# A readiness planner for the feed-forward items of a scan kernel, with unrolled loops and products kept in PSUM

## Chip, cores, metric

One core of one Trainium2 chip. The metric is the device time of one execution in microseconds: the median of three runs, 334.46 (333.77 to 335.0).

## What is computed

The kernel first integrates an ODE over 32 time steps for 32 batch rows of 256 channels, by the classical four-stage Runge-Kutta rule; then every resulting q goes as a token through a mixture-of-experts feed-forward, which is added to the input x.

```
def derivative(q, p, drive):
    dq = q - q**3 / 3 - p + drive + tanh(q) @ coupling.T + bias
    dp = 0.08 * (q + 0.7 - 0.8 * p)
# 32 steps: four derivatives each, then q, p = clip(q + ..., -20, 20), clip(p + ..., -20, 20)
tokens = all q, (32 * 32, 256)
shared = silu(tokens @ ws_gate) * (tokens @ ws_up) @ ws_down           # 512 columns
topw, topi = top_k(softmax(tokens @ router_w), 4); topw /= sum(topw)   # 32 experts
routed = sum over experts of combine * (silu(tokens @ w_gate[e]) * (tokens @ w_up[e])) @ w_down[e]   # 96 columns each
out = x + shared + routed
```

## The kernel before

**Stages and chunks.** The scan is a serial chain: 32 steps of four stages, 128 stages. Four steps make a chunk of 16 stages, whose 4 x 32 = 128 tokens then fill the partitions of one feed-forward. So there are 8 chunks (`NC`), and while the scan computes chunk c, the feed-forward of chunk c-1 (and the late part of c-2) is woven in between. In a stage ScalarE takes tanh twice (`th_hi` in fp16, L521; `th` in fp32, L522) and the square (L525), GpSimd subtracts them to `th_lo` (L436), TensorE multiplies by the coupling matrix in a group of twelve small matmuls (`couple`, L881 to L887: four per half need `th_hi` alone, then it waits for `th_lo`), VectorE makes the cubic (L664) and `base` (L684) and then y (L692, or `q_raw`/`q_new` at the end of a step, L695 and L700), from which the next stage's tanh starts.

**Feed-forward.** 3584 hidden columns are cut in 7 groups of 512 (`NG`, `GC`). fp32 accuracy comes from splitting operands into an fp16 high and low part, so gate and up are six matmuls of 512 columns each per group (`project`, L894), into two gate banks and three up banks of PSUM (`up_bank`: two in turn, the third for the last group). Then silu on ScalarE (L581), the products silu * up * weight on VectorE into the SBUF buffer `hid` (L774, 4 to 6 pieces by expert), the high part on ScalarE (L588), the low part on VectorE in two halves (L784), a transposing DMA on SyncE's queue (`turn`, L394), and four down units of two matmuls (L931, L933). At the end VectorE adds part and x (`finish`, L790, L793) and SyncE sends four DMAs (L388).

**Weights.** 15 loads (`ORDER`) go from HBM to staging buffers; each is split in two pieces of 768 (or 512) columns, high on ScalarE (L572) and low on VectorE (L714), in chunks 0 to 2, at stages written out by hand (`HIGH_AT`, `LOW_AT`). The next load into a buffer waits for its pieces.

**Order of the work.** The place of every gate, up and down unit among the 16 + 16 stages of a chunk is the table `MATRIX`, filled by counting columns; downs stand six blocks behind (`DOWN_LAG`). ScalarE's and VectorE's items are put by `place` in the first stage with room. VectorE takes items up to `EARLY` columns ahead of the cubic, the rest between base and y. The table is the same for each chunk. Chunks 0 to 2 and the tail are written out, chunks 3 to 7 are one loop (`Fori`) on each engine; GpSimd's loop begins at chunk 1. Tokens are gathered step by step in `q_hi` and `q_lo` (L554, L468) and copied to `tok_hi` and `tok_lo` at a chunk's end (L561, L564), for which TensorE waits at its first gate matmul. On SyncE all loads but the last stand ahead of the first transpose.

## Time and profile before

| | us | share of span |
|---|---|---|
| median of three runs | 334.46 | |
| profiled execution | 333.99 | |
| its span, first to last instruction | 332.1 | |
| TensorE busy | 285.8 | 86% |
| VectorE busy | 260.4 | 78% |
| ScalarE busy | 227.9 | 69% |
| GpSimd busy | 149.2 | 45% |

TensorE's granted clock is 1.00 throughout, which is 2.4 GHz. Some 1.9 us of the execution lie around the span. Busy time of TensorE is modelled and overlaps, so distances between starts say more. Times in views of the timeline are counted from the start of the span. In rows, PE is TensorE, PEld its weight loads, DVE VectorE, ACT ScalarE, POOL GpSimd, SPq SyncE's queue.

### The profile page before, as it was taken

What the parts mean: (1) busy time and instruction counts of PE and PEld (TensorE: products, weight loads), DVE (VectorE), ACT (ScalarE), POOL (GpSimd) and SP (SyncE); (2) the same over time, 40 slices, a digit from 0 to 9 for tenths busy, and PEclk for the clock granted to TensorE, in tenths of its full rate; (3) what the DMA queues carried; (4) which work ended last, traced back from release to release, by engine and by line L of the source; (5) the groups of instructions that cost most, each with busy time, mean ns of one, the idle gap of its engine ahead of it and who ended that gap; (6) DMA issues with size and microseconds to landing.
All of it is one profiled execution on the core that took longest, in us unless ns stands there. A gap on an engine that the chain in (4) does not pass through costs nothing.

```text
span 332.1 us, 9698 instructions
## 1 busy us (share of the span) xinstructions
PE 285.8 (86%) x2711; PEld 159.7 (48%) x2711; DVE 260.4 (78%) x1137; ACT 227.9 (69%) x1022; POOL 149.2 (45%) x364
## 2 busy tenths in 40 slices
PE   2335486779889998999999999999999999999994
PEld 1223243345445554555455545555555555554552
DVE  1677779999889878889788888888888888886461
ACT  5779978787777686777677777776777758653220
POOL 3666536464435454555455445544554445410000
PEclk9999999999999999999999999999999999999999
DMA  5998870411822644133313242323331223272352
GB/s 153 248 241 192 253 234 23 128 32 38 156 39 50 42 82 64 34 68 71 71 32 63 47 80 46 63 47 63 63 63 40 55 50 64 44 101 59 63 103 58
DMA packets 83325, 28.42 MB, mean 86 GB/s; under 512 B 76866, under 2 KB 82788, under 8 KB 83300
## 3 DMA queue, kind: packets, MB, share of 16 engines
q1 hardware_dynamic: 83300, 28.13, 41.8%
q8 instruction: 11, 0.18, 0.2%
q14 instruction: 14, 0.11, 0.1%
HBM read 12.39 MB, written 1.05 MB: 40 GB/s over the span
## 4 chain that ended last, share of the span: by engine, by line
PE 41%; DVE 23%; ACT 13%; issue 13%; POOL 6%; DVEq 1%; SPq 1%; DMA 1%; POOLq 0%; ACTq 0%
PE ps_up L894 11%; PE ps_gate L894 10%; PE ps_out L931 9%; DVE hid L774 6%; PE ps_out L933 4%; DVE hid L784 3%; POOL th_lo L436 3%; DVE y L692 2%; PE ps_scan L886 2%; DVE base L684 2%; ACT th_hi L521 2%; ACT y_by L528 2%; ACT th L522 2%; DVE ps_cube L664 1%; ACT wd L572 1%
## 5 line engine op out<-in xcount | busy, mean ns | idle before, releaser
L436 POOL TENSOR_TENSOR th_lo<-th,th_hi 128x64 f16<-128x64 f32 x128 | 46.8, 366 | 92.4 <-ACT th L522 92.4
L774 DVE SCALAR_TENSOR_TENSOR hid<-ps_up,comb,silu 128x96 f32<-128x96 f32 (+2 forms) x288 | 71.1, 297 | 8.0 <-issue 3.3
L931 PE MATMUL ps_out<-wd,hidT 128*128 128x512 f16 x224 | 76.9, 378 | 0.0
L886 PE MATMUL ps_scan<-th_lo,coup_hi 128*128 128x32 f16 x256 | 43.4, 182 | 21.3 <-POOL th_lo L436 20.4
L933 PE MATMUL ps_out<-wd,hidT 128*128 128x256 f16 x224 | 60.9, 272 | 0.0
L881 PE MATMUL ps_scan<-th_hi,coup_hi 128*128 128x32 f16 x256 | 45.3, 182 | 13.9 <-ACT th_hi L521 13.4
L784 DVE TENSOR_TENSOR hid<-hid 128x256 f16<-128x256 f32 x112 | 53.1, 485 | 3.5 <-ACT hid L588 2.2
L521 ACT ACTIVATE th_hi<-y 128x64 f16<-128x64 f32 x96 | 24.2, 252 | 46.1 <-DVE y L692 45.2
L882 PE MATMUL ps_scan<-th_hi,coup_hi 128*128 128x32 f16 x256 | 44.3, 178 | 0.0
L884 PE MATMUL ps_scan<-th_hi,coup_lo 128*128 128x32 f16 x256 | 44.3, 178 | 0.0
L883 PE MATMUL ps_scan<-th_hi,coup_lo 128*128 128x32 f16 x256 | 44.3, 178 | 0.0
L894 PE MATMUL ps_gate<-wg_hi,tok_hi 128*128 128x512 f16 x112 | 42.9, 383 | 1.5 <-ACT tok_lo L564 1.0
L881 PEld LDWEIGHTS ps_scan<-th_hi,coup_hi 128*128 128x128 f16 x256 | 25.7, 101 | 37.2 <-ACT th_hi L521 26.8
L894 PE MATMUL ps_up<-wu_hi,tok_hi 128*128 128x512 f16 x112 | 42.9, 383 | 0.0
L894 PE MATMUL ps_gate<-wg_lo,tok_hi 128*128 128x512 f16 x112 | 42.9, 383 | 0.0
L894 PE MATMUL ps_up<-wu_lo,tok_hi 128*128 128x512 f16 x112 | 42.8, 382 | 0.0
L894 PE MATMUL ps_gate<-wg_hi,tok_lo 128*128 128x512 f16 x112 | 42.8, 382 | 0.0
L581 ACT ACTIVATE silu<-ps_gate 128x512 f32<-128x512 f32 x56 | 32.5, 580 | 15.0 <-PE ps_gate L894 15.0
L894 PE MATMUL ps_up<-wu_hi,tok_lo 128*128 128x512 f16 x112 | 42.7, 381 | 0.0
L887 PE MATMUL ps_scan<-th_lo,coup_hi 128*128 128x32 f16 x256 | 42.2, 178 | 0.0
L886 PEld LDWEIGHTS ps_scan<-th_lo,coup_hi 128*128 128x128 f16 x256 | 24.7, 97 | 27.3 <-POOL th_lo L436 25.9
L588 ACT ACTIVATE hid<-hid 128x512 f16<-128x512 f32 x56 | 34.4, 615 | 3.8 <-DVE hid L774 3.7
(106 smaller groups left out, 712.8 us busy)
## 6 DMA issues: line engine op xcount, KB each, us to landing
stage_g<-in_L_ffn_w_gate_dram SPq DMA_DIRECT2D x8, 384.0 KB, 5.8
stage_u<-in_L_ffn_w_up_dram SPq DMA_DIRECT2D x8, 384.0 KB, 6.5
stage_d<-in_L_ffn_w_down_dram SPq DMA_DIRECT2D x4, 768.0 KB, 6.8
out_dram<-x_tok SPq DMA_DIRECT2D x32, 32.0 KB, 1.6
x_tok<-in_x_dram SPq DMA_DIRECT2D x4, 224.0 KB, 6.3
hidT<-hid SPq DMA_TRANSPOSE x56, 3.1
stage_g<-in_L_ffn_ws_gate_dram SPq DMA_DIRECT2D x2, 256.0 KB, 3.4
stage_u<-in_L_ffn_ws_up_dram SPq DMA_DIRECT2D x2, 256.0 KB, 3.0
```

The costliest lines, as they stand in the source:

```text
L436: tt(th_lo[:, :, :], th[:, :, :], th_hi[:, :, :], sub).then_inc(th_lo_ok, 1)
L774: last = stt(out=hid[:, g % HS, a:b], in0=up_bank(g)[:, a:b], scalar=CSCALE if e is None else comb[:, e:e + 1], in1=silu_slot(g)[:, a:b], ...
L784: tt(hid16[:, g, 1, half], hid[:, g % HS, half], hid16[:, g, 0, half], ALU.subtract).then_inc(hlo_ok, 1)
L881: mm(acc, coup_hi[:, 0, to], th_hi[:, 0, :], start=True, stop=False)
L882: mm(acc, coup_hi[:, 1, to], th_hi[:, 1, :], start=False, stop=False)
L883: mm(acc, coup_lo[:, 0, to], th_hi[:, 0, :], start=False, stop=False)
L884: mm(acc, coup_lo[:, 1, to], th_hi[:, 1, :], start=False, stop=False)
L886: mm(acc, coup_hi[:, 0, to], th_lo[:, 0, :], start=False, stop=False)
L887: last = mm(acc, coup_hi[:, 1, to], th_lo[:, 1, :], start=False, stop=True)
L894: return mm(ps[:, :], tok[:, n, :], w[:, n, g * GC:(g + 1) * GC], start=(i == 0), stop=(i == 3 * NH - 1))
L931: mm(ps_out[:, :], hidT[:, g, i, :], wd[:, tile, :, :].rearrange("p a h -> p (a h)"), start=(g == 0 and i == 0), stop=False, skip_group_ch ...
L933: last = mm(ps_out[:, H:2 * H], hidT[:, g, GT + i, :], wd[:, tile, 0, :], start=False, stop=final, skip_group_check=True)
```

## The change

- A function `plan` is run when the program is built. Going through all 128 stages and what follows, it keeps a clock for VectorE, ScalarE and TensorE with a cost for every item, and in each stage gives each engine the most urgent item that is ready, until the stage's budget is full. It writes four lists per stage (VectorE ahead of the cubic, VectorE between base and y, ScalarE, TensorE) and SyncE's order of loads, transposes and sends. It replaces `MATRIX`, `place`, `HIGH_AT` and `LOW_AT`. Its stage lengths, costs and margins are constants.
- All loops are written out.
- Products are written over the up values in PSUM; `hid` is gone. The high and low parts read from there, the low part in one instruction of 512 columns. The three up banks go round over all groups, and an up unit waits for the low part three groups before.
- `tok_hi` and `tok_lo` have three slots and are written directly; the copies are gone.
- Weight loads are split in four pieces instead of two (60 in all); VectorE makes the high part of five of them.
- `comb` has two slots, `silu` three.

```diff
-HS = 4
+PIECES = 2 * NH
+NGS = 2
+LOWS = 1
...
-        tok_hi = sb("tok_hi", [P, NH, SPC * B], F16)
-        tok_lo = sb("tok_lo", [P, NH, SPC * B], F16)
+        tok_hi = sb("tok_hi", [P, 3, NH, SPC, B], F16)
+        tok_lo = sb("tok_lo", [P, 3, NH, SPC, B], F16)
...
-        silu = sb("silu", [P, 4, GC])
-        hid = sb("hid", [P, HS, GC])
+        silu = sb("silu", [P, 3, GC])
...
-        comb = sb("comb", [P, E])
+        comb = sb("comb", [P, 2, E])
...
-        def up_bank(g):
-            return ps_up[g % 2 if g < NG - 1 else 2]
+        def up_bank(n):
+            return ps_up[n % 3]
...
+        def needed_by(piece):
+            u, kind = ORDER[piece // PIECES]
+            return 1.5 * u + (DOWN_LATER if kind == DOWN else 0) - SPLIT_LEAD
+        def plan():
+            length = [LENGTHS[min(T // STG, len(LENGTHS) - 1)] + LENGTH_BY_K[T % 4] for T in range(NC * STG)]
+            length += [2.0] * (2 * STG)
...
+            def heads(engine):
...
+                if engine == "tensor":
...
+                        if kind == "up" and n >= 3:
+                            ready = max(ready, end_of("low", n - 3, 1))
+                        out.append((n, 0.2155, ready, (kind, f, g, i % (3 * NH))))
...
+                        ready = end_of("low", n, 1) + 3.3
...
+                        out.append((n + DOWN_AGE, 0.324, ready, ("down", f, g, i)))
+                elif engine == "scalar":
...
+                        out.append((needed_by(p), 0.08 + 0.00088 * piece_width(p), landing(p // PIECES), ("hi", p)))
...
+                        out.append((n, 0.48, ready, ("silu", n)))
...
+                        out.append((n + 0.2, 0.52, ready, ("high", n)))
+                else:
...
+                        out.append((n, 0.125 + 0.0011 * (b - a), ready, ("product", n, j)))
...
+                        out.append((n + LOW_AGE, 0.34 if LOWS == 2 else 0.61, end_of("high", n), ("low", n, j)))
...
+                return sorted(out)
...
+            def fill(engine, out, begin, end, spare):
+                clock[engine] = max(clock[engine], begin)
+                while True:
+                    for _, cost, ready, item in heads(engine):
+                        start = max(clock[engine], ready)
+                        if ready <= clock[engine] + PATIENCE[engine] and start + cost <= end + spare:
+                            break
+                    else:
+                        return
+                    clock[engine] = start + cost
+                    take(engine, item, clock[engine])
+                    out.append(item)
+            t = 7.3
+            for T, span in enumerate(length):
...
+                if scan:
+                    fill("vector", stage[EARLY], t + (0.40, 0.14, 0.14, 0.65)[k], t + SQUARE_AT, SPARE[0])
+                    clock["vector"] = max(clock["vector"], t + SQUARE_AT) + 0.42
+                    free = t + (1.43, 1.14, 0.99, 1.40)[k]
+                    fill("scalar", stage[ONACT], free, t + span + 0.26, SPARE[1])
+                    fill("vector", stage[LATE], t + SQUARE_AT + 0.42, t + span, SPARE[2])
+                    fill("tensor", stage[ONPE], t + 1.1, t + span + COUPLE_AT, SPARE[3])
+                    clock["tensor"] = max(clock["tensor"], t + span + COUPLE_AT) + 0.31
...
+        LENGTHS, LENGTH_BY_K = [1.834, 2.243, 2.163, 2.086], [0.221, -0.0, -0.069, -0.14]
+        ON_VECTOR = [21, 22, 51, 54, 59]
...
+        STAGES, SYNC = plan()
...
                 if u >= depth:
 
-                    sp.wait_ge(w_hi_ok, split_count(u - depth, kind))
                     sp.wait_ge(w_lo_ok, split_count(u - depth, kind))
...
+            for kind, n, g in SYNC:
+                if kind == "load":
+                    load(n)
+                elif kind == "turn":
+                    turn(n, g)
+                else:
+                    send(n)
...
-            with pool.Fori(1, NC) as c:
+            for c in range(1, NC):
                 chunk(c)
...
-                nc.scalar.activation(tok_hi[:, :, :], q_hi[:, :, :, :].rearrange("p n s b -> p n (s b)"), ACT.Copy)\
-                    .then_inc(tok_ok, 1)
...
+                nc.scalar.activation(tok_hi[:, c % 3, :, s, :], q_new[:, :, s, :], ACT.Copy).then_inc(qhi_ok, 1)
...
-                nc.scalar.activation(hid16[:, g, 0, :], hid[:, g % HS, :], ACT.Copy).then_inc(hhi_ok, 1)
+                nc.scalar.activation(hid16[:, g, 0, :], up_bank(NG * f + g)[:, :], ACT.Copy).then_inc(hhi_ok, 1)
...
+                if piece in ON_VECTOR:
...
+                    ts(hi, src, WSCALE, None, ALU.mult).then_inc(w_hi_here, 1)
...
-                last = stt(out=hid[:, g % HS, a:b], in0=up_bank(g)[:, a:b],
-                           scalar=CSCALE if e is None else comb[:, e:e + 1], in1=silu_slot(g)[:, a:b],
+                last = stt(out=up_bank(n)[:, a:b], in0=up_bank(n)[:, a:b],
+                           scalar=CSCALE if e is None else comb[:, f % 2, e:e + 1], in1=silu_slot(n)[:, a:b],
                            op0=ALU.mult, op1=ALU.mult)
...
-                half = slice(j * GC // 2, (j + 1) * GC // 2)
-                tt(hid16[:, g, 1, half], hid[:, g % HS, half], hid16[:, g, 0, half], ALU.subtract).then_inc(hlo_ok, 1)
+                part_of = slice(j * GC // LOWS, (j + 1) * GC // LOWS)
+                tt(hid16[:, g, 1, part_of], up_bank(NG * f + g)[:, part_of], hid16[:, g, 0, part_of], ALU.subtract)\
+                    .then_inc(hlo_ok, 1)
...
+                ffn_work(STAGES[T][0])
+                if scan:
+                    before_coupling(c, s, k)
+                ffn_work(STAGES[T][1])
+                if scan:
+                    after_coupling(c, s, k)
...
-                            pe.wait_ge(tok_ok, 2 * (f + 1))
+                            pe.wait_ge(qhi_ok, SPC * (f + 1))
+                            pe.wait_ge(qlo_ok, SPC * (f + 1))
...
-                        if 2 <= g < NG - 1:
-                            pe.wait_ge(hid_ok, n - 1)
-                        elif g < 2 and not first(f):
-                            pe.wait_ge(hid_ok, n - 2)
-                    last = project(up_bank(g), wu_hi, wu_lo, g, i)
+                        if n >= 3:
+                            pe.wait_ge(hlo_ok, LOWS * (n - 2))
+                    last = project(up_bank(n), wu_hi, wu_lo, f, g, i)
...
-            with pe.Fori(3, NC) as c:
-                chunk(c, True, True)
...
+                for kind, f, g, i in STAGES[T][3]:
+                    unit(f, kind, g, i)
```

In `plan`, `take` notes when an item ends, `landing` when a load has landed; `PATIENCE`, `SPARE`, `COUPLE_AT`, `SQUARE_AT`, `DOWN_AGE` and `LOW_AGE` are constants.

## Rows read from the trace of the kernel before

**Rows 1.** Stretches: window, length; busy (count) of PE, PEld, DVE, ACT, POOL; clock; DMA

```profile
5.34:40.85 35.51, 15.04 (x208) 9.23 (x208) 23.47 (x82) 29.88 (x136) 21.31 (x45) 1.00 1.08 241
...
40.85:79.63 38.78, 30.15 (x286) 15.17 (x287) 34.45 (x138) 31.47 (x131) 20.00 (x45) 1.00 0.31 90
...
79.63:118.65 39.02, 34.79 (x338) 19.42 (x337) 34.94 (x146) 28.62 (x128) 19.69 (x44) 1.00 0.47 77
...
187.95:222.58 34.63, 33.63 (x337) 19.13 (x336) 29.50 (x139) 25.02 (x122) 17.29 (x44) 1.00 0.30 57
...
291.80:332.06 40.26, 36.04 (x195) 18.90 (x193) 20.24 (x83) 10.59 (x20) 0.48 (x1) 1.00 0.42 74
```

**Rows 2.** Timeline of TensorE, two places of a loop turn: start, us, engine, line, operation

```profile
198.97 0.38 PE L931 MATMUL ps_out<-wd,hidT 128*128 128x512 f16 x1
...
199.30 0.38 PE L931 MATMUL ps_out<-wd,hidT 128*128 128x512 f16 x1
...
217.11 0.18 PE L881 MATMUL ps_scan<-th_hi,coup_hi 128*128 128x32 f16 x1
...
217.41 0.38 PE L894 MATMUL ps_up<-wu_lo,tok_hi 128*128 128x512 f16 x1
...
217.62 0.38 PE L894 MATMUL ps_up<-wu_hi,tok_lo 128*128 128x512 f16 x1
```

**Rows 3.** Waits, one loop turn: who waited <- for whom: us in total, times, longest

```profile
PEld ps_scan L886 <- POOL th_lo L436: 1.2, 3, 0.5
...
PE ps_scan L886 <- POOL th_lo L436: 0.8, 2, 0.4
```

**Rows 4.** Timeline of the tail: last up matmul, last high part, last matmul

```profile
319.66 0.38 PE L894 MATMUL ps_up<-wu_hi,tok_lo 128*128 128x512 f16 x1
...
321.06 0.63 ACT L588 ACTIVATE hid<-hid 128x512 f16<-128x512 f32 x1 [1.16 <-DVE hid L774]
...
327.57 0.27 PE L933 MATMUL ps_out<-wd,hidT 128*128 128x256 f16 x1
```

**Rows 5.** Timeline of ScalarE in chunk 0: starts of two stages

```profile
9.12 0.26 ACT L521 ACTIVATE th_hi<-y 128x64 f16<-128x64 f32 x1 [1.44 <-DVE y L692]
...
10.74 0.24 ACT L521 ACTIVATE th_hi<-y 128x64 f16<-128x64 f32 x1
```

**Rows 6.** Timeline of VectorE in chunk 0; in brackets the idle time before

```profile
13.25 0.95 DVE L714 SCALAR_TENSOR_TENSOR wg_lo<-stage_g,wg_hi 128x768 f16<-128x768 f32 x1
...
14.11 0.23 DVE L664 SCALAR_TENSOR_TENSOR ps_cube<-ps_cube,y 128x64 f32<-128x64 f32 x1
...
15.73 0.23 DVE L664 SCALAR_TENSOR_TENSOR ps_cube<-ps_cube,q_new 128x64 f32<-128x64 f32 x1 [0.35 <-ACT ps_cube L525]
...
16.59 0.22 DVE L692 SCALAR_TENSOR_TENSOR y<-ps_scan,base 128x64 f32<-128x64 f32 x1 [0.37 <-PE ps_scan L887]
```

**Rows 7.** Timeline of GpSimd in chunk 0

```profile
13.29 1.08 POOL L436 TENSOR_TENSOR th_lo<-th,th_hi 128x64 f16<-128x64 f32 x1 [1.01 <-ACT th L522]
...
15.73 0.30 POOL L436 TENSOR_TENSOR th_lo<-th,th_hi 128x64 f16<-128x64 f32 x1
```

**Rows 8.** VectorE groups: chunks 0 to 2, whole span, tail: busy, mean ns | idle

```profile
L784 DVE TENSOR_TENSOR hid<-hid 128x256 f16<-128x256 f32 x22 | 10.7, 510 | 1.2 <-ACT hid L588 1.2
...
L648 DVE SCALAR_TENSOR_TENSOR coup_lo<-ps_gate,coup_hi 128x512 f16<-128x512 f32 x1 | 0.7, 692 | 0.0
...
L784 DVE TENSOR_TENSOR hid<-hid 128x256 f16<-128x256 f32 x20 | 7.7, 418 | 1.1 <-ACT hid L588 1.0
```

**Rows 9.** Waits of SyncE's queue

```profile
SPq L363 <- DVE wd L714: 27.3, 2, 14.2
```

**Rows 10.** DMA issues: count, median us from issue to landing

```profile
hidT<-hid SPq DMA_TRANSPOSE x56, 3.1
```

**Rows 11.** Timeline of one group: first up matmul, end of its low part

```profile
212.40 0.38 PE L894 MATMUL ps_up<-wu_hi,tok_hi 128*128 128x512 f16 x1
...
223.96 0.84 DVE L784 TENSOR_TENSOR hid<-hid 128x256 f16<-128x256 f32 x1
```

More of the change, by code:

```diff
@@ L313, in build @@
-        EARLY = 600
-        def vector_columns(item):
-            kind, g, j = item
-            return {"route": 100, "product": 200, "low": 320, "finish": 320}[kind]
-        def place(table, load, room, item, columns, slot):
-            while load[slot % STG] + columns > room:
-                slot += 1
-            load[slot % STG] += columns
-            table[slot].append(item)
-            return slot
-        at = after("down", NG - 1)
-        for j in range(2):
-            at = place(VECTOR, vector_load, VECTOR_ROOM, ("finish", 0, j), H + 60, at)
@@ L330, in build, with piece_width @@
-        for g in range(NG):
-            at = place(SCALAR, scalar_load, SCALAR_ROOM if g < NG - 1 else 2 * SCALAR_ROOM, ("silu", g, 0), GC,
-                       min(after("gate", g), STG - 1))
-            at = max(at, after("up", g) + 1)
-            for j, (_, a, b) in enumerate(segments(g)):
-                at = place(VECTOR, vector_load, VECTOR_ROOM, ("product", g, j), b - a + 100, at)
-            at = place(SCALAR, scalar_load, SCALAR_ROOM, ("high", g, 0), GC, at + 1)
-            for j in range(2):
-                at = place(VECTOR, vector_load, VECTOR_ROOM, ("low", g, j), GC // 2 + 60, at + 1 - j)
-            assert at < before("down", g)
+        def piece_width(piece):
+            return (UW if ORDER[piece // PIECES][0] < NU - 1 else SI) // 2
@@ L839, in _ @@
[L839 to L846 removed]
+                        hidden_low(*divmod(n, NG), *j)
+                    else:
+                        finish(n, *j)
```

462 lines of the change are left out of this document (236 added, 226 removed).

## The prediction

> **What bounds the kernel now.** I read the trace in this order: busy time by stretch, the distances between matmuls, TensorE's waits, the end, and then the start. The stretches [rows 1] are chunk 0, chunks 1 and 2, one turn of the loop (chunks 3 to 7 are alike, 34.6 us each) and the tail after the last scan stage. The reader should see that no engine is full over the whole span, and that the limit changes: in chunks 1 and 2 VectorE is busy 89% (34.94 of 39.02 us in chunk 2) and TensorE waits; in a loop turn VectorE has 5 us free and TensorE 1.
>
> TensorE's modelled busy time overlaps, so I price it by start-to-start distances [rows 2]: a gate or up matmul takes 0.215 us (217.41 to 217.62), a coupling of twelve matmuls 0.30 (217.11 to 217.41), a down unit 0.33 (two matmuls, 198.97 to 199.30), 0.325 over several. A chunk's feed-forward is 84 x 0.215 + 28 x 0.325 = 27.2 us; its scan work is 16 x 0.30 + 0.4 for logits = 5.2. So a loop turn holds 32.4 us of matmuls in 34.6: TensorE bounds it, with 2.2 us idle. Those 2.2 are mostly waits inside the coupling for `th_lo` [rows 3], whose wait is shown partly under the weight loads.
>
> All TensorE work after chunk 0 is 8 x 27.2 + 7 x 4.8 + 8 x 0.4 = 254.4 us. The span is then 40.85 (end of chunk 0) + 254.4 + TensorE's idle time + 4.5 from the last matmul to the end [rows 4] = 332.05, so idle is 32.3. By the matmul counts [rows 1], less 196 a chunk for couplings and logits, chunk 1 holds 90 feed-forward matmuls (24.2 us of work with the scan's, 14.6 idle), chunk 2 holds 142 (32.7, 6.3 idle); five loop turns have 11; the tail has almost none. No order removes the 254.4. The change can only move the end of chunk 0 and shrink the 32.3.
>
> **Chunk 0.** A clean stage takes 1.62 us (tanh at 9.12 and at 10.74 [rows 5]); with the ends of steps, which have a few instructions more, I take 1.68 as the mean. From 9.12 to 40.85 fifteen stages take 31.7, so 6.5 more than clean ones. The rows show why: a whole weight piece of 768 columns runs on VectorE where the cubic should start, which waits for it until 14.11, and the `th_lo` subtraction on GpSimd beside it takes 1.08 us instead of 0.30 [rows 6, 7]. The change makes 60 half pieces of 30. A piece occupies 0.86 us (13.25 to 14.11), a half one a little over half, say 0.46; ahead of the next cubic VectorE idles 0.35 [rows 6], so a half sticks out by some 0.12. Eleven whole pieces now cost 0.6 each; 22 halves would cost 2.6 in all. Gain 3.85 (bounds 0 and 6.5): chunk 0 ends at 37.0.
>
> **Chunks 1 and 2** go by VectorE. Its busy time in chunks 0 to 2 is 23.47 + 34.45 + 34.94 = 92.9 us [rows 1]. Thirty more pieces add 0.06 each, 1.8. Five high parts move from ScalarE to VectorE: no row shows that form; it costs over 0, and less than a low half piece, so up to 2.3; I take 1.8, near the upper end, as it streams the same columns. Two low halves of a group (22 in 10.7 us, so 0.97 for two) become one of 512 columns out of PSUM. The nearest row is the one subtraction that reads 512 columns from PSUM, 692 ns [rows 8], so I save 0.28 x 14 groups = 3.9; bounds: nothing saved, and 0.33 (two of 510 less 692). Products now written to PSUM are priced at no change: 64 columns into PSUM take 0.23 us and into SBUF 0.22 [rows 6]; at 0.01 times 40 a chunk it would be 0.4 us of an engine with room. Sum 92.6. At chunk 2's share of 0.895 that is 103.4 us, so chunk 2 ends at 108.8 (now 118.65).
>
> From 37.0 to 108.8 are 71.8 us. In them TensorE can do the scan work of two chunks (10.4) and the feed-forward of tokens 0 and 1 but for the downs of the last two or three groups (54.4 - 3.3): idle 10.3 instead of 20.9. This needs downs to come when ready. Now all but the last load stand ahead of every transpose in SyncE's queue, and two of these waits take 27.3 us [rows 9]; afterwards loads, transposes (3.1 us from issue to landing [rows 10]) and sends are merged by planned time. Each load still waits for its buffer's low parts, and whatever stands behind it waits too: a late split would hold up a transpose, and then downs.
>
> **Loop turns.** The fixed table puts a block's downs six blocks behind and gives stages uneven amounts; in some, products and lows ahead of y delay it and TensorE runs dry in the next coupling. The planner fills VectorE only to the y of each stage and TensorE evenly. On average 27.2/16 = 1.7 us of units stand between couplings, more than a clean stage needs to bring `th_lo` back. I halve the idle time to 1.1 a chunk (bounds 0.3 and 2.2): 5.5 for five. The two copies a chunk into `tok_hi` and `tok_lo` and the loop's branches are costed at nothing: TensorE has other units meanwhile, and its idle time in the loop is accounted for by `th_lo` [rows 3]. The tail is already straight code and issues matmul after matmul, so fetching is bounded near zero on that side.
>
> **Tail.** The last up matmul starts at 319.66; after its products the high part starts at 321.06 [rows 4]. With 0.63 for it, 0.69 for the low part and 3.1 for the transpose, the last group's downs could start 5.8 us after TensorE has issued that up. One to two groups of earlier downs (1.3 each) fill part. Now downs six groups behind cover it wholly; this cover goes, and 4.0 us of idle time appears (3.2 to 4.5). The downs of the chunk before that now fill the tail are done earlier, in the idle time of chunks 1 and 2, which is counted there.
>
> **Sum:** 37.0 + 254.4 + 10.3 + 5.5 + 4.0 + 4.5 = 315.7 of span, 16.35 less. The profiled execution took 333.99, so 317.6; it lies 0.5 under the median of 334.46, so as a median **318 us**.
>
> **Rivals.**
> (a) The gap only changes place in the loop. VectorE serves products, lows and y in one order, and each instruction taken ahead of y is still ahead of y. Then loop turns keep 2.2 idle and only the ends gain: 318 + 5.5 = 323.5. For it: VectorE is busy 85% there. Against it: it has 5 us free a turn.
> (b) The low part saves nothing. If reading PSUM makes one instruction of 512 columns as long as the two halves together, 3.9 us stay on VectorE in chunks 0 to 2, chunk 2 ends 3.9/0.895 = 4.4 later, and the time is 322. Against it: 692 ns [rows 8] out of PSUM. For it: in the tail, where GpSimd rests, a half takes 418 ns, not 510 [rows 8], so part of today's price is not the low part's own. The Trainium skill (VectorE: DVE Perf Modes, The TRN2 errata) speaks for this rival: it puts a VectorE instruction's fixed cost at 120 cycles from PSUM and 58 from SBUF, at 0.96 GHz, which makes 658 ns for one of 512 from PSUM and 654 for two of 256 from SBUF, an estimate by that page. The trace's 692 is near the first of these, and its 510 is far above the half of the second.
> (c) Nearly full. VectorE reaches 0.92 in chunks 0 to 2 (chunk 2 ends at 106.0, 7.5 idle), loop turns keep 0.6, the tail 3.2: 37.0 + 254.4 + 7.5 + 3.0 + 3.2 + 4.5 = 309.6, or 312 as a median. For it: the finer pieces; against: 89% is the most VectorE does in a chunk now.
> (d) Slower: the PSUM bank becomes the bound. Now an up bank is free after its products; then it is held until the low part has read it, and three banks serve all groups. The same path now, from the first up to the low part's end, takes 12.4 us [rows 11]; three banks then allow a group every 4.13, under the 4.8 that TensorE needs. If ScalarE's high or VectorE's low slips by two stages, 4.3 us, the hold is 16.7, a group 5.57, a loop turn 39.0 instead of 33.5: 318 + 27 = 345. It ends above today's time from a hold of 15.8 us. The up at TensorE's head also stops the coupling behind it.
> (e) Nothing in sum: the finer pieces and the merged SyncE queue cost as much as the planner wins: 334.
>
> **Chances.** Forecast 0.44, (a) 0.18, (b) 0.08, (c) 0.16, (d) 0.09, (e) 0.05. A measurement of this kernel can tell about 0.5% from no change. Forecast, (a), (b) and (c) are all faster: 0.86; within 0.5%: 0.05; slower: 0.09. The range takes in (c) and, above (a), the upper bound of chunk 0 or of the low part (3.9 to 4.4) with some margin: 311 to 329; (d) and (e) are left out.
>
> **What would show it.** Right: chunk 0 ends near 37 us, chunk 2 near 109, loop turns take about 33.5, low parts about 0.69 us each, TensorE idles some 4 us before the last downs. Wrong: chunks 1 and 2 as long as now with VectorE under 85%, loop turns of 34.6 or more, an up matmul waiting for the low part (rival d), or a transpose standing behind a load on SyncE.

## Result, and the profile after

| | before | after |
|---|---|---|
| median, us | 334.73 (333.77 to 335.05) | 331.97 (331.28 to 332.15) |
| profiled execution, us | 333.99 | 332.04 |
| its span, us | 332.1 | 330.3 |

The ratio is 0.992 (0.989 to 0.994). The forecast was 318, with 311 to 329 as its range: the sign is right, the size is not, by 14 us. Rival (e), nothing in sum, with its 334 lies nearest.

The stretches of the changed kernel, columns as in [rows 1]: chunks 0, 1, 2, one turn (chunk 4) and the tail.

```profile
5.51:41.05 35.54, 14.86 (x208) 9.10 (x206) 26.56 (x97) 32.00 (x150) 21.20 (x45) 1.00 1.12 257
41.05:80.88 39.83, 32.84 (x306) 17.88 (x307) 36.39 (x147) 32.18 (x141) 20.28 (x45) 0.91 0.38 98
80.88:119.15 38.27, 35.34 (x344) 19.29 (x342) 33.34 (x147) 26.41 (x125) 16.99 (x44) 1.00 0.38 57
...
152.20:187.14 34.94, 33.09 (x337) 18.77 (x336) 27.47 (x129) 24.18 (x119) 16.57 (x45) 1.00 0.30 58
...
290.54:330.26 39.72, 32.15 (x169) 16.04 (x167) 19.06 (x70) 9.50 (x18) 0.31 (x1) 1.00 0.34 67
```

Against [rows 1], chunk 0 is as long as before, with 3.1 us more of VectorE and 15 instructions more in it; chunks 1 and 2 together are as long as before (78.1 for 77.8), though 26 matmuls more are done in them; the tail has 26 fewer and is only 0.5 shorter. The clock of chunk 1 is 0.91. Three waits of the whole run have grown: the kernel before waits 0.2 us in all for a transpose, and 4.4 for `tz`, a step of the router on ScalarE (who waited <- for whom: us, times, longest):

```profile
PEld ps_out L981 <- DMA hidT<-hid: 14.3, 14, 2.3
...
PE ps_out L981 <- DMA hidT<-hid: 7.9, 7, 1.9
...
DVE ez_den L819 <- ACT tz L683: 7.8, 7, 1.1
```

TensorE now stands at the first down matmul of a group, its weight load ahead of it, until the transpose has landed. Why the transposes are late is seen on the timelines (VectorE's low part, SyncE's queue, TensorE's first down) and in the DMA view of two windows, 115 to 122 us and 212 to 215.5 us (queues that fetch instructions: packets, MB, share; then transposes, count, median us to landing):

```profile
269.02 1.23 SPq L499 DMA_TRANSPOSE hidT<-hid  x1
270.30 1.97 SPq L493 DMA_DIRECT2D out_dram<-x_tok  x4
...
270.88 0.68 DVE L859 TENSOR_TENSOR hid<-ps_up,hid 128x512 f16<-128x512 f32 x1
...
272.37 10.25 SPq L499 DMA_TRANSPOSE hidT<-hid  x3
...
276.94 0.39 PE L981 MATMUL ps_out<-wd,hidT 128*128 128x512 f16 x1 [1.50 <-DMA hidT<-hid]
```

```profile
q8 instruction: 1, 0.02, 1.1%
q14 instruction: 1, 0.01, 0.3%
...
hidT<-hid SPq DMA_TRANSPOSE x2, 4.6
...
hidT<-hid SPq DMA_TRANSPOSE x1, 3.0
```

In chunks 4 to 7 the second group's transpose is issued 0.8 to 1.9 us after its low part, while the issuing of the four sends holds SyncE. And seven transposes behind 115 us land after 3.4 to 4.9 us instead of 3.05; into each of them a fetch of instructions falls. Others land in time although a fetch falls into them: one issued at 183.67, with a fetch of 16 KB from 183.81 on, takes 3.02. The code of the loops was fetched once; written out, it is fetched all through the run.

The clock, in chunk 1 (busy PE, PEld, DVE, ACT, POOL; clock, DMA), and first matmuls of down units in that stretch and behind it on TensorE's timeline:

```profile
70.00:72.00 2.00, 0.66 (x12) 0.46 (x12) 1.93 (x9) 1.90 (x11) 1.40 (x3) 0.80 0.00 0
72.00:74.00 2.00, 0.49 (x11) 0.39 (x12) 2.00 (x7) 1.72 (x9) 1.52 (x4) 0.50 0.00 0
74.00:76.00 2.00, 2.00 (x15) 0.99 (x12) 2.00 (x7) 1.74 (x8) 0.67 (x2) 0.50 0.07 12
```

```profile
74.63 0.63 PE L981 MATMUL ps_out<-wd,hidT 128*128 128x512 f16 x1
...
75.27 0.63 PE L981 MATMUL ps_out<-wd,hidT 128*128 128x512 f16 x1
...
78.32 0.38 PE L981 MATMUL ps_out<-wd,hidT 128*128 128x512 f16 x1
...
78.64 0.38 PE L981 MATMUL ps_out<-wd,hidT 128*128 128x512 f16 x1
```

From 68 to 74 us TensorE had only couplings; the granted clock fell to 0.5, which is 1.2 GHz, and a down unit then takes 0.64 us, not 0.32. Stage 30 (the fifteenth of chunk 1) takes 3.46 us. The head of chunk 1 shows the same level, although the view prints 1.00 there (its gate and up matmuls on the timeline):

```profile
46.55 0.63 PE L946 MATMUL ps_gate<-wg_lo,tok_hi 128*128 128x512 f16 x1
46.98 0.55 PE L946 MATMUL ps_gate<-wg_hi,tok_lo 128*128 128x512 f16 x1
47.37 0.38 PE L946 MATMUL ps_up<-wu_hi,tok_hi 128*128 128x512 f16 x1
47.59 0.38 PE L946 MATMUL ps_up<-wu_lo,tok_hi 128*128 128x512 f16 x1
```

The first matmuls of 512 columns stand 0.43 us apart, those from 47.37 on 0.215. The trace has no record of the clock before 47.3 us, so 1.00 ahead of that is not a measured clock; the six gate matmuls at the head of the chunk take 1.2 us more for it.

Prices in chunk 0, first the changed kernel's, then those of the kernel before (line, shape, count; busy, mean ns):

```profile
L664 ACT ACTIVATE wg_hi<-stage_g 128x384 f16<-128x384 f32 x16 | 7.7, 519 | 1.3 <-DMA stage_g<-in_L_ffn_w_gate_dram 1.3
...
L792 DVE SCALAR_TENSOR_TENSOR wg_lo<-stage_g,wg_hi 128x384 f16<-128x384 f32 x13 | 6.9, 558 | 0.4 <-ACT wg_hi L664 0.4
```

```profile
L572 ACT ACTIVATE wg_hi<-stage_g 128x768 f16<-128x768 f32 x6 | 4.9, 830 | 0.0
...
L714 DVE SCALAR_TENSOR_TENSOR wg_lo<-stage_g,wg_hi 128x768 f16<-128x768 f32 x6 | 5.8, 959 | 0.5 <-ACT wg_hi L572 0.5
```

By these durations two halves cost VectorE 0.16 us more than a whole piece and ScalarE 0.21 more. But an instruction's end overlaps the next one's start, as VectorE's timeline shows, so the price is the distance of starts:

```profile
19.56 1.02 DVE L792 SCALAR_TENSOR_TENSOR wg_lo<-stage_g,wg_hi 128x384 f16<-128x384 f32 x2
20.49 0.23 DVE L736 SCALAR_TENSOR_TENSOR ps_cube<-ps_cube,y 128x64 f32<-128x64 f32 x1
...
22.31 0.55 DVE L792 SCALAR_TENSOR_TENSOR wg_lo<-stage_g,wg_hi 128x384 f16<-128x384 f32 x1
22.78 0.22 DVE L736 SCALAR_TENSOR_TENSOR ps_cube<-ps_cube,y 128x64 f32<-128x64 f32 x1
```

A half takes 0.47 us of VectorE, where a whole piece took 0.87, and 0.41 of ScalarE, where a whole one took 0.73 (medians in chunk 0). At 20.49 the cubic starts behind two halves, 0.93 us after the first of them.

### The profile page after: what moved, and what is told of

Its sections match the earlier page's. It is cut to its first block, busy times and chain, and to the rows that moved or that the text cites. A ratio compares the mean times of both kernels' runs of the same rounds, so it can differ in the third digit from the quotient of the medians.

```text
span 330.3 us, 8848 instructions
## 1 busy us (share of the span) xinstructions
PE 282.8 (86%) x2711; PEld 157.8 (48%) x2711; DVE 254.7 (77%) x1116; ACT 223.0 (68%) x1031; POOL 142.9 (43%) x364
## 4 chain that ended last, share of the span: by engine, by line
PE 43%; DVE 23%; DMA 10%; ACT 9%; issue 7%; SPq 4%; POOL 2%; DVEq 0%; ACTq 0%; POOLq 0%
PE ps_gate L946 11%; PE ps_up L946 11%; PE ps_out L981 9%; DMA hidT<-hid 9%; DVE ps_up L849 6%; PE ps_out L983 5%; DVE hid L859 3%; SPq L493 2%; DVE y L764 2%; DVE ps_cube L736 2%; DMA stage_g<-in_L_ffn_w_gate_dram 1%; PE ps_scan L938 1%; POOL th_lo L540 1%; ACT wg_hi L664 1%; DVE base L756 1%
## 5 line engine op out<-in xcount | busy, mean ns | idle before, releaser
L981 PE MATMUL ps_out<-wd,hidT 128*128 128x512 f16 x224 | 79.6, 384 | 8.7 <-DMA hidT<-hid 7.9
L540 POOL TENSOR_TENSOR th_lo<-th,th_hi 128x64 f16<-128x64 f32 x128 | 43.5, 340 | 98.3 <-ACT th L625 97.7
L849 DVE SCALAR_TENSOR_TENSOR ps_up<-ps_up,comb,silu 128x96 f32<-128x96 f32 (+2 forms) x288 | 72.6, 305 | 8.8 <-PE ps_up L946 8.6
L983 PE MATMUL ps_out<-wd,hidT 128*128 128x256 f16 x224 | 61.7, 275 | 0.0
L933 PE MATMUL ps_scan<-th_hi,coup_hi 128*128 128x32 f16 x256 | 44.1, 181 | 16.0 <-ACT th_hi L624 14.4
L934 PE MATMUL ps_scan<-th_hi,coup_hi 128*128 128x32 f16 x256 | 43.2, 178 | 0.0
L935 PE MATMUL ps_scan<-th_hi,coup_lo 128*128 128x32 f16 x256 | 43.2, 178 | 0.0
L936 PE MATMUL ps_scan<-th_hi,coup_lo 128*128 128x32 f16 x256 | 43.2, 178 | 0.0
L946 PE MATMUL ps_gate<-wg_hi,tok_lo 128*128 128x512 f16 x112 | 42.8, 382 | 0.0
L679 ACT ACTIVATE hid<-ps_up 128x512 f16<-128x512 f32 x56 | 32.4, 580 | 12.9 <-DVE ps_up L849 12.9
L859 DVE TENSOR_TENSOR hid<-ps_up,hid 128x512 f16<-128x512 f32 x56 | 38.2, 683 | 3.5 <-ACT hid L679 3.3
L981 PEld LDWEIGHTS ps_out<-wd,hidT 128*128 128x128 f16 x224 | 21.9, 98 | 35.0 <-DMA hidT<-hid 14.3
```

The source lines that it names most:

```text
L540: tt(th_lo[:, :, :], th[:, :, :], th_hi[:, :, :], sub).then_inc(th_lo_ok, 1)
L849: last = stt(out=up_bank(n)[:, a:b], in0=up_bank(n)[:, a:b], scalar=CSCALE if e is None else comb[:, f % 2, e:e + 1], in1=silu_slot(n)[:, ...
L859: tt(hid16[:, g, 1, part_of], up_bank(NG * f + g)[:, part_of], hid16[:, g, 0, part_of], ALU.subtract)\
L933: mm(acc, coup_hi[:, 0, to], th_hi[:, 0, :], start=True, stop=False)
L934: mm(acc, coup_hi[:, 1, to], th_hi[:, 1, :], start=False, stop=False)
L935: mm(acc, coup_lo[:, 0, to], th_hi[:, 0, :], start=False, stop=False)
```

## Experiments

Idle time of TensorE below is what the distance between two matmul starts has beyond the price of [rows 2], summed; twelve repeated matmuls (2.6 us), where a kernel has them, are counted as idle. Each kernel's median stands with its ratio to the kernel before run beside it (333.9 to 334.3), and is read against the changed kernel's 331.97. Beside that one the kernel before took 334.73, so between two sets of runs a difference below 1 us says little.

### Waits of the downs, and the clock

**Sends moved back in SyncE's order.**

```diff
+            for i in range(len(order) - 1):
+                if order[i][0] == "send" and order[i + 1][0] == "turn":
+                    order[i], order[i + 1] = order[i + 1], order[i]
```

> The changed kernel, with one edit: where SyncE's order had a chunk's four sends directly ahead of a transpose, the two change places. Theory (in-order queues without slack): in chunks 3 to 7 TensorE stands 4.5 us at the first down matmul of a group for its transpose, and in the second group of each chunk that transpose was issued 0.8 to 2.15 us after its low part because sends stood ahead. Then these transposes issue 0.03 us after the low part, the waits for the transpose in chunks 3 to 7 fall from 4.5 to some 2.5 us, and the time is 329.5 to 331 instead of 332.0. Rival (the sends cost nothing, the waits come from slow landings alone, which coincide with instruction fetches): issue delays go away but the waits stay over 4 us and the time is 331.5 to 332.5. The rest of the waits, under either, stands where a fetch of 16 KB falls into a transpose.

328.97 (ratio to before 0.984, 0.981 to 0.988): 3.0 less. But the edit does another thing than the expectation says. The swap repeats as the loop goes on, so a chunk's sends move behind every transpose that follows, up to where the next chunk's sends stood. In chunks 4 to 7 four sends still stand between the first and the second group's transpose, one chunk older (SyncE, this run):

```profile
268.49 1.23 SPq L503 DMA_TRANSPOSE hidT<-hid  x1
269.77 1.96 SPq L497 DMA_DIRECT2D out_dram<-x_tok  x4
271.83 14.23 SPq L503 DMA_TRANSPOSE hidT<-hid  x4
```

There the second group's transpose still issues 0.8 to 2.0 us after its low part, and idle time in chunks 3 to 7 only went from 8.7 to 8.0; what sends behind these transposes would give was not measured. The rest came in chunks 1 and 2 (1.2, half of it a shorter stretch at the lower clock, which no send explains) and in the tail (0.8), where two transposes that had issued 2.15 and 0.83 us late now issue at once. Fetches still meet transposes.

**TensorE kept busy.**

```diff
+                if T in (27, 28):
+                    pe.wait_ge(silu_ok, 5)
+                    for _ in range(6):
+                        mm(ps_gate[0][:, :], ...,
+                           start=True, stop=True)
```

> The changed kernel, with twelve matmuls more that repeat work into a free gate bank, six each behind the couplings of stages 27 and 28, where TensorE has no unit for some 1.4 us each while the granted clock falls. Theory (the clock): the granted clock stays 1.00 through chunk 1 (now 0.5 between 72 and 78 us), a down unit there takes 0.33 us instead of 0.64, stage 30 takes some 1.6 us less than 3.46, and as VectorE idles in that stage (1.56 to 3.21 us after its start) nothing else takes the time: 330.0 to 330.8 instead of 332.0. Rival (chunk 1 goes by VectorE): the clock stays up but chunk 2 begins no more than 0.4 us earlier and the time is 331.6 to 332.3.

330.16 (0.986, 0.984 to 0.989; executions from 329.0 to 332.5). Two of the windows above:

```profile
72.00:74.00 2.00, 1.43 (x10) 0.48 (x8) 2.00 (x7) 1.72 (x9) 1.52 (x4) 1.00 0.04 8
74.00:76.00 2.00, 1.96 (x19) 1.21 (x20) 2.00 (x7) 1.86 (x8) 0.67 (x2) 1.00 0.00 0
```

The clock stays at 1.00, stage 30 takes 2.19 us and chunk 1 38.59: so far the theory is shown. What it is worth at the end is less sure: the profiled execution is the slowest of the four (332.52), and there the 1.0 us by which chunk 2 ends earlier is lost again in chunks 3 to 7, with more waits for transposes. With the sends moved as well:

> The changed kernel with sends behind the transposes and the repeated matmuls of stages 27 and 28, without the later downs. Theory (the two losses are separate): stage 30 falls from 2.94 us (with the sends moved) to 2.19, the rest stays, so 328.0 to 328.6, against 329.0 with the sends alone. Rival (what one stage gives back, the next takes): 328.8 to 329.3.

328.88 (0.984, 0.983 to 0.986). The two edits don't add: stage 30 is 2.19 us, but transposes are waited for longer in chunks 3 to 7 (idle time 9.2).

**And a longer reckoning for transposes.**

The sends and the repeated matmuls stay as in the run above.

```diff
-                        ready = end_of("low", n, 1) + 3.3
+                        ready = end_of("low", n, 1) + 4.6
```

> The changed kernel with three edits: sends behind the transposes (as in the run with that alone, 329.0), the repeated matmuls in stages 27 and 28 (alone 330.2), and the planner reckoning 4.6 us from a low part to its transpose's landing instead of 3.3. Theory (three separate losses that add): waits for the transpose in chunks 2 to 7 fall from 6.7 us to under 1.5, the clock is 1.00 in chunk 1, and the time is 325 to 327. Rival (later downs only push waits elsewhere, to couplings or the end): the waits for transposes go but the time is that of the two other edits, 327.2 or more.

329.01 (0.984, 0.982 to 0.986). No down waits in chunks 3 to 7 any more, and yet idle time there is 8.3: ahead of downs it fell from 4.5 to nothing, and ahead of couplings it rose from 4.1 to 8.0, so it only changed its place, as rival (a) of the prediction had it. The third stage of chunk 5 shows one way (VectorE's timeline):

```profile
190.61 0.19 DVE L823 TENSOR_SCALAR ez_den<-tz 128x32 f32<-128x32 f32 x1 [1.12 <-ACT tz L687]
...
191.33 0.49 DVE L853 SCALAR_TENSOR_TENSOR ps_up<-ps_up,silu 128x128 f32<-128x128 f32 x2
191.73 0.22 DVE L740 SCALAR_TENSOR_TENSOR ps_cube<-ps_cube,y 128x64 f32<-128x64 f32 x1
```

A step of the router (`ez_den`) waits 1.12 us for ScalarE ahead of the cubic, then two products run, and the cubic starts 2.2 us after its tanh.

### Chunk 0

**Drive on VectorE**: fourteen ScalarE instructions of stages 8 to 14 become `tensor_scalar` on VectorE behind y.

> The changed kernel, with the fourteen drive instructions of chunk 0 (0.36 us each, in stages 8 to 14) on VectorE, behind y, instead of on ScalarE. Theory (ScalarE is the limit in chunk 0: busy 32.0 of 35.5 us, and the tanh of stages 9 to 15 starts 0.17 to 0.65 us after y's end instead of 0.03): the tanh follows y within 0.05 us again, and the seven stages take up to 3.2 us less together; as VectorE then has 0.5 us more a stage, I take half back: chunk 0 ends at 39.0 to 40.0 instead of 41.05, time 330 to 331. Rival (VectorE's pieces are the limit in these stages too): chunk 0 ends at 41 to 43 and the cubic moves back by what the tanh gained.

334.71 (1.002, 1.000 to 1.003). Chunk 0 ends at 43.5, later even than the rival's 41 to 43: the theory falls, and VectorE is no freer than ScalarE in these stages.

**One half piece a stage.**

```diff
+                        if T < STG and item[0] in ("hi", "lo") and out:
+                            continue
```

> The changed kernel with at most one half piece a stage on each of ScalarE and VectorE in chunk 0 (16 high and 15 low ones instead of 27 and 25). Theory (each half piece in chunk 0 costs some 0.35 us, paid anyway later): a stage of chunk 0 with one piece takes 1.7 to 1.75 us instead of 2.1, so chunk 0 ends at 36 to 37 instead of 41.05, as the forecast had it; but the ten pieces come back in chunks 1 and 2, where VectorE has no room, and 163 units instead of 123 are left behind the scan: 333 to 337. Rival (chunk 0 need not be that long): chunk 2 ends by 112 and the time is 329 or less. Second rival (ScalarE's drive instructions hold stages 8 to 14 anyway): chunk 0 ends at 39 or later.

345.20 (1.032, 1.030 to 1.035). Chunks 0 and 1:

```profile
5.45:37.37 31.92, 15.12 (x208) 9.31 (x208) 21.08 (x85) 27.64 (x140) 19.77 (x45) 1.00 0.98 202
37.37:78.74 41.37, 29.18 (x269) 15.55 (x270) 35.47 (x140) 34.26 (x148) 21.20 (x45) 0.79 0.58 147
```

With 15 low and 16 high halves in it, one low half ahead of each cubic but the first, chunk 0 ends at 37.4, where the forecast put it. But chunk 1 is longer, with 37 matmuls fewer and a clock of 0.79, and the tail takes 51.4 us for 39.7, so the run is slower than the theory had it (333 to 337): under this planner the early splits are worth far more than the time of chunk 0. The lower clock has a part in it that no run separates.

**Whole pieces**, `PIECES = NH`, all high parts on ScalarE:

> The changed kernel with weights in whole pieces again (768 or 512 columns, 30 in all, none of the high parts on VectorE), planned by the same planner. Two halves cost VectorE 1.15 us where a whole one cost 0.97, and ScalarE 1.03 where it cost 0.83. Theory (the half pieces pay by fitting): the planner puts 10 whole low parts into chunk 0 (12.5 wholes' worth before) and leaves more TensorE work for the end, 156 units behind the scan instead of 123, some 8 us; chunks 0 to 2 may win 4 us of that back by the cheaper pieces, so 334 to 340 instead of 332.0. Rival (the halves' price is why the forecast failed): chunk 0 ends at 38 or earlier, chunk 2 by 112, and the time is 330 or less.

346.13 (1.035, 1.033 to 1.038), more than the theory had. The planner gets 10 whole low pieces into chunk 0; the tail takes 47.8 us.

**No high part on VectorE**, `ON_VECTOR = []`:

> The changed kernel with all high parts of the weights on ScalarE again (five half pieces less on VectorE, of 0.28 to 0.42 us each, 2.0 in all). Theory (chunks 1 and 2 go by VectorE): 2.0/0.895 = up to 2.2 us less until the end of chunk 2, time 330 to 331. Rival (ScalarE is as full as VectorE in chunks 0 and 1, 32.0 of 35.5 and 32.2 of 39.8 us, so the move balances the two): the time is 332 to 334.

332.72 (0.995, 0.993 to 0.997): the rival is right, the move of five high parts only balances the two engines.

### Products in PSUM, one low part

**Low part in two**, `LOWS = 2`:

> The changed kernel with the low part in two halves of 256 columns again, both read from PSUM. Theory (one instruction saves a fixed cost): a half takes 0.42 to 0.5 us, two take 0.84 to 1.0 against 0.68 measured for one, 2 to 4 us more on VectorE in chunks 0 to 2, where it has no room, so chunk 2 ends 1 to 4 us later and the time is 333 to 335.5. Rival (b) of the prediction in its measured form (the low part out of PSUM saves nothing that decides): two halves take 0.7 or less together, or the time stays within 331.5 to 332.5.

340.44 (1.019, 1.015 to 1.023), and its low parts (min/median/max ns, in the view of the tile):

```profile
L859 DVE TENSOR_TENSOR hid<-ps_up,hid x112: 406/414/425, 54.3 to 328.5; 128x256 f16<-128x256 f32 x112
```

Two halves take 0.83 us against 0.68 for one; from start to start it is 0.67 against 0.60. Two halves from SBUF took 0.97 in [rows 8], so rival (b)'s premise falls either way. The cost goes beyond VectorE, since the plan also comes out otherwise: the tail is 3.2 us longer, with idle time of 6.7.

**Products to SBUF:**

```diff
-                last = stt(out=up_bank(n)[:, a:b], ...
+                last = stt(out=hid[:, n % 4, a:b], ...
...
-                            pe.wait_ge(hlo_ok, LOWS * (n - 2))
+                            pe.wait_ge(hid_ok, n - 2)
```

> The changed kernel with products written to a buffer in SBUF again (four slots), high and low parts reading from there, and an up unit waiting for the products three groups before instead of the low part. The plan comes out item for item the same. Theory (the bank's hold decides nowhere; only the prices differ): a low part of 512 columns from SBUF takes 0.6 to 0.95 us against 0.68, th_lo on GpSimd takes longer beside it, products change by under 0.01 us: 332 to 335 instead of 332.0, and no up matmul starts earlier against its stage. Rival (d) of the prediction (the hold of up to 21.9 us in chunk 1 is a bound): up matmuls of chunks 1 and 2 start earlier and the time is 330 or less.

334.12 (1.000, 0.999 to 1.002): PSUM products pay 2.1 us here. All engines run their instructions in the same order in both, and banks that are free earlier win nothing; nor does an up matmul of the changed kernel wait for a low part. So the hold bounds nothing (up to 21.9 us in chunk 1, from 66.08 to 88.00, and 6 to 10 in chunks 3 to 7): rival (d) falls. The rows, high and low part:

```profile
L680 ACT ACTIVATE hid<-hid x56: 612/614/631, 53.6 to 321.6; 128x512 f16<-128x512 f32 x56
L860 DVE TENSOR_TENSOR hid<-hid x56: 674/684/972, 54.3 to 322.2; 128x512 f16<-128x512 f32 x56
```

### The planner's clock, and the router

**Measured stage lengths**, with the sends moved as above: `LENGTHS = [2.08, 2.45, 2.35, 2.12]`.

> The changed kernel with sends behind the transposes (alone 329.0) and the planner's stage lengths set near those measured: 2.08, 2.45, 2.35 and 2.12 us instead of 1.83, 2.24, 2.16 and 2.09. Theory (the plan fails because its clock is 12 us behind the chip at the end of chunk 2, so it takes items as ready, and its stages as full, at the wrong places): waits for th_hi and th_lo in chunks 1 and 2 fall, chunk 2 ends 2 to 4 us earlier, and the time is 325 to 327. Rival (a longer stage in the plan only takes in more items ahead of y and gets longer itself): chunk 0 ends later than 41.2 us and the time is 330 or more.

342.33 (1.023, 1.022 to 1.025). The rival is right: longer planned stages take in more and get longer (chunk 0 ends at 42.8, chunk 1 takes 43.0 us), and TensorE idles 8.7 in the tail.

**Router links behind base** (the last six, with products that need them):

```diff
...
+            links = [item for item in early if item[0] == "route" and item[2] >= 5]
+            if links:
+                links += [item for item in early if item[0] == "product" and item[1] // NG == T // STG - 1]
+                early[:], late[:0] = [item for item in early if item not in links], links
```

> The changed kernel with its plan untouched but for the last six links of the router in the third and fourth stage of each chunk (with the products of that stage that need them): they stand behind base instead of ahead of the cubic. Theory (the links wait 1.1 us for ScalarE there with the cubic behind them): VectorE's wait for tz falls from 7.8 to under 2 us, stage 2 of a chunk from 2.58 to 2.1 to 2.2 us, stage 3 from 2.56 to 2.2 to 2.4; in chunks 1 and 2 that comes off in full (1.0 to 2.5 us each), in chunks 3 to 7 only up to TensorE's idle time (some 0.5 each): 326 to 329 instead of 332.0. Rival (TensorE's or VectorE's work in these stages fills them anyway, or the gap turns into waits elsewhere): 331 or more.

331.05 (0.991, 0.989 to 0.993), not to be told from 331.97. With the sends and the repeated matmuls:

> The same, with the sends behind the transposes and the repeated matmuls in stages 27 and 28 (together 328.9 without this). Theory (separate losses add): 2 to 4 us less than 328.9, so 325 to 327. Rival (waits for transposes take the place, since downs then come sooner against their transposes): 328 or more, with more idle time at the first down of a group.

328.76 (0.984, 0.982 to 0.985), no less than without the links. In both, the waits for `tz` are gone from chunks 3 to 7, and TensorE waits longer there for transposes (4.0 and 4.5 us, where it was 3.1 and 3.9) and for `th_hi` (1.4 in both).

### The kernel before with parts of the change

**Loops written out**: the four `Fori` become Python loops.

> The kernel before, with its four loops written out and nothing else changed. Theory (unrolled code is fetched all through the run and the fetches slow the transposes): instruction fetches in the stretch of chunks 3 to 7, of which the kernel before has none, some ten of 16 KB and ten of 8 KB; some transposes there land 3.4 to 5 us after issue instead of 3.1; but downs stand six blocks behind, so no down waits for them and the time is 333.5 to 335 (334.7 before). Rival (the loops' branches and table-driven waits cost time): 332 or less. Second rival (fetches stall an engine): 336 or more.

331.50 (0.993, 0.991 to 0.995): as fast as the changed kernel. The first rival is right, and a turn goes from 34.63 to 34.20 us in the mean. The theory's fetches are there as well, here in the window 172 to 178 us with two transposes, 3.6 us in the median:

```profile
q8 instruction: 1, 0.02, 1.1%
...
hidT<-hid SPq DMA_TRANSPOSE x2, 3.6
```

But only one down waits in the whole run (0.7 us, in chunk 2), as downs stand six blocks behind.

**And products in PSUM**, three banks going round, one low part:

> The kernel before with its loops written out (alone 331.5), its products written over the up values in PSUM, three banks going round, and one low part of 512 columns; table, whole weight pieces and token copies as before. Theory (PSUM products pay 2.1 us, as the run with them undone shows, 334.1 against 332.0, and need no planner): 329 to 330. Rival (under the old table the bank is held until late low parts and up matmuls wait): 332 or more, with up matmuls waiting for the low part in the loop part.

323.67 (0.969, 0.967 to 0.971), 7.8 less and far beyond the theory. **And tokens without copies:**

> The same, and tokens written directly into three slots without copies. Theory (the copies cost TensorE 0.16 us of waiting a chunk and ScalarE two instructions): 0.5 to 1.5 us less, so 328 to 329.3; then everything of the change but the planner and the half pieces is faster than the changed kernel (332.0), and the planner's order costs about 3 us net. Rival (the planner is what wins): 331 or more.

320.14 (0.959, 0.957 to 0.960), 3.5 less, where the theory had 0.5 to 1.5. Chunks 1 and 2, a turn (chunk 4) and the tail:

```profile
40.87:78.00 37.13, 29.13 (x286) 14.95 (x287) 33.43 (x134) 30.46 (x130) 19.91 (x45) 1.00 0.31 94
78.00:114.28 36.28, 33.65 (x338) 19.25 (x337) 32.88 (x140) 27.44 (x127) 19.44 (x44) 1.00 0.50 84
...
146.97:179.88 32.91, 32.57 (x338) 18.88 (x337) 28.07 (x132) 24.17 (x120) 16.61 (x44) 1.00 0.42 57
...
277.86:318.34 40.48, 36.27 (x197) 19.04 (x194) 19.73 (x73) 9.81 (x19) 0.31 (x1) 0.98 0.38 73
```

A turn is TensorE's work and 0.3 to 0.5 us. So the planner's order and the half pieces, with the slots that go with them, cost 12 us net.

### The place of the downs

```diff
-        DOWN_LATER, SPLIT_LEAD, DOWN_AGE, LOW_AGE = 3.18, 1.224, -10.555, 0.977
+        DOWN_LATER, SPLIT_LEAD, DOWN_AGE, LOW_AGE = 3.18, 1.224, 5.0, 0.977
```

> The changed kernel with one constant of the planner changed: DOWN_AGE from -10.555 to 5.0, so that a group's downs rank behind the gate and up matmuls of the five groups after it instead of ahead of all. Theory (downs taken at once cost their cover): waits for the transpose fall from 2.2 us in chunk 2, 4.5 in chunks 3 to 7 and 3.9 in the tail to under 1.5 in all, and as TensorE then always has a down in hand the idle time of chunks 3 to 7 falls from 8.7 to under 4: 322 to 326. Rival (as in the run that reckoned 4.6 us for a transpose: the waits only move to the couplings, since the stages are filled unevenly): waits for transposes go in the loop part, idle time there stays at 6 or more, and the time is 327 to 330.

321.68 (0.962, 0.960 to 0.963): 10.3 us from one constant. Chunk 2, a turn (chunk 5) and the tail:

```profile
81.38:118.30 36.92, 34.91 (x343) 19.53 (x342) 33.86 (x150) 26.04 (x124) 17.20 (x44) 1.00 0.36 62
...
185.11:218.55 33.44, 33.38 (x339) 19.36 (x338) 27.27 (x132) 24.18 (x120) 16.60 (x45) 1.00 0.34 61
...
285.68:320.33 34.65, 30.44 (x162) 15.61 (x160) 17.17 (x64) 8.37 (x16) 0.31 (x1) 0.97 0.38 69
```

In the view of the down matmuls' line no wait for a transpose is left. The time is a little under the theory's 322 to 326, and the rival's waits at the couplings don't come: idle time in chunks 3 to 7 is 3.0. With the router links and the repeated matmuls too:

> The same, with the router's last six links behind base and the repeated matmuls in stages 27 and 28. Theory: up to 1.8 us less than e1 for the clock and 1 to 2 for the links, so 319 to 323, level with the old table (320.1). Rival: less than 1.5 us below e1, and the old table stays the faster order.

320.13 (0.958, 0.956 to 0.959), 1.55 less, level with the old table and the fastest of the planned ones.

## Why the prediction was wrong

| term, us | forecast | changed | downs later | old table, other parts |
|---|---|---|---|---|
| chunk 0 ends | 37.0 | 41.05 | 41.2 | 40.9 |
| TensorE's work after it | 254.4 | 255.1 | 255.2 | 254.8 |
| idle, chunks 1 and 2 | 10.3 | 17.0 | 16.4 | 16.5 |
| idle, chunks 3 to 7 | 5.5 | 8.7 | 3.0 | 1.6 |
| idle, tail | 4.0 | 3.9 | 0 | 0 |
| last matmul to end | 4.5 | 4.5 | 4.5 | 4.5 |
| span | 315.7 | 330.3 | 320.3 | 318.3 |

(The work is the span less the other rows.) The span is 14.6 us over the forecast: 4.05 stand in chunk 0, 6.7 in the idle time of chunks 1 and 2, 3.2 in that of chunks 3 to 7, and 0.7 in the work. The tail's term and the end came out as forecast.

- **Chunk 0, forecast 3.85 less: the step that failed is the gap counted for every half.** The price of a half was right (0.47 us from start to start, forecast 0.46). But I let each of 22 halves stand in a gap of 0.35 ahead of a cubic, and there are only 16 cubics. The planner put 27 halves on VectorE (25 low, 2 high) and 27 on ScalarE (22 low and 24 high halves' worth before), and in ten of fifteen gaps VectorE has two or three halves ahead of the cubic. A second one delays it: the cubic at 20.49 could have started at 20.19, when the square that it needs had ended. With 15 low halves, one ahead of each cubic but the first, chunk 0 does end at 37.4, at 13 us net. ScalarE's drive as the cause, formed after the result, fell with the drive run.
- **Chunks 1 and 2, forecast 10.3 idle, measured 17.0: wrong, in two places.** VectorE's busy time in chunks 0 to 2 was 96.3, not 92.6. From start to start, low pieces take 3.4 us more than before (forecast 1.8), high pieces 2.0 (1.8), and low parts 1.9 less (3.9): I saved 0.28 on 14 groups, while [rows 8] have the halves of only 11 in these chunks, and 13 stand there now. And I divided the whole by chunk 2's share of 0.895, chunk 0 included, where the scan chain leaves VectorE at 0.75 (26.56 of 35.54). In chunks 1 and 2 themselves the share is 0.893, as forecast; there is more work left for them. Of the 17.0, some 1.3 stand at the lower clock from 71 to 78 us and 1.2 at the head of chunk 1, which no sentence foresaw.
- **Downs "when ready": the premise that cost most.** I counted their early place as a gain, and the cover that goes (downs six groups behind) only in the tail. There it cost 3.9, as said. But downs ranked ahead of all else stand at the head of an in-order queue, with no stock of matmuls behind which a late transpose or a thin stage could hide. Ranked behind five groups, they leave 3.0 us idle in chunks 3 to 7 and none in the tail: 9.6 of the 10.3 us. Of these 9.6, 3.9 are the price that the forecast had in the tail, and 3.2 are what chunks 3 to 7 took beyond it. The listed sign, a transpose behind another item of SyncE, came true with sends instead of loads; what those sends cost stays open, as no run moved them from there.
- **Loop turns:** 33.05 to 35.35, 34.3 in the mean, forecast 33.5. Rival (a) was right for the planned order as given: removing the waits for transposes (4.6 us reckoned) left 8.3 idle. Why that run and the one with another rank differ so much is read only in part (two products ahead of the cubic); it wasn't separated further.
- **Low part, forecast 0.69: right**, 0.68. Its worth was mis-sized: I gave it 3.9 us of VectorE in chunks 0 to 2 and nothing later. With the old table, PSUM products and the single low part gave 7.8, and 4.8 of it in chunks 3 to 7 (a turn from 34.2 to 33.2), where I had given them no part.
- **Branches and token copies, costed at nothing: wrong.** TensorE's waits in the loop were for `th_lo`, as [rows 3] show, but what an engine does beside the scan lengthens the chain that ends in these waits. With the copies out, the weight loads in chunks 3 to 7 wait 1.7 us for `th_hi` and `th_lo` instead of 4.1, and their 1.7 us for `tok_lo` are gone; the copies were worth 3.5 us. How the loops cost 2.7 is not seen in the waits.
- **In sum:** loops, PSUM products and tokens are worth 14 us, almost what I forecast for the whole, and by other terms; the planned order and the half pieces take 12 back, 10.3 by one constant. Half pieces under the old table weren't run, so the rest of the 12 isn't divided between the two.

## What to carry to other kernels

Work that becomes ready through a long DMA did badly at the head of an in-order queue: kept as stock, it covered its own latency and most thin places of the others. A change of many parts is measured by parts, on the old order too: here three of them were worth 14 us and a constant of the fourth hid 10. A share read in one stretch prices only stretches with the same limit. And a gap can be filled once: pieces are to be counted against gaps, not priced one by one.

## What the hardware showed

- **Code that isn't looped is fetched during the run, and a fetch can delay a DMA transpose that it meets.** Between 150 and 290 us the kernel before has no fetch and no transpose over 3.1 us. Written out, it fetches 16 KB about every 13 us, and of its 35 transposes in chunks 3 to 7 six take 3.4 to 4.1 us, all with a fetch between issue and landing; 14 others with a fetch are in time, and without a fetch none is late. In the changed kernel they take up to 4.9. The Trainium skill (Runtime: NRT & Kernel Launch, Instruction fetch mechanics) has the sequencer fetch blocks of 16 KiB through a DMA queue of its own, mostly hidden, and says that branches break this and speak for full unrolling. The trace's fetches of 16 KB on one queue agree (others of 8 KB stand beside them), and so does the sign of the 2.7 us of the written-out loops. But no fetch stands in the looped stretch, so it was not fetches that cost the 2.7; and written out, a fetch is hidden only where nobody waits for the DMA that it meets.
- **A subtraction of 512 columns takes the same from PSUM (0.681) and SBUF (0.684); half of it from PSUM takes 0.414.** The Trainium skill (VectorE: DVE Perf Modes, The TRN2 errata) has (N + 151)/0.96 ns for an fp32 tensor_tensor, 0.691 and 0.424: the trace agrees within 3%. The fixed costs of 120 and 58 cycles, which the prediction cited, would set PSUM and SBUF 0.065 apart, which these two rows don't show.
- **The clock was at its lower level where TensorE had couplings and little else.** In chunk 1 it fell to 0.5 after couplings alone (68 to 74 us). In chunk 0 the views print 1.00, and the text on the kernel before says 1.00 throughout, but there is no record of the clock there. A coupling's matmuls last 188 ns in chunk 0 (the second to fourth of six), as from 72 to 77.5 us, and 176 from 52 to 68; and the first matmuls of 512 columns are twice as far apart as later ones, until 47.4 us in the changed kernel and 49.1 in the one before. By these signs chunk 0 ran at the lower level in both, and the clock rose after the first matmuls of chunk 1's feed-forward.
